# A matmul chain of eight banks finished bank by bank, with VectorE's work and the loads put in the order of its results

**Trace summary.** The page is one execution under the profiler, slowest core; times in us unless marked ns, Lnnn a source line. Parts: engine busy times, 40 slices in busy tenths (PEclk is TensorE's granted clock), DMA queues, the critical chain, the costliest instruction groups (busy, mean ns, idle before and its releaser), DMA issues.

```text
span 633.1 us, 7035 instructions; the slowest of 8 cores (622.4 to 633.1 us)
## 1 busy us (share of the span) xinstructions
PE 568.9 (90%) x2560; PEld 252.0 (40%) x2560; DVE 328.4 (52%) x284; ACT 281.4 (44%) x236; POOL 142.3 (22%) x189
## 2 busy tenths in 40 slices
PE   1879999999999999999999992789999999997960
PEld 0324444444444444444444441334444444443420
DVE  0324400002777776677777641364665666566861
ACT  3052013235776777777777710423433334342332
POOL 1105020001300000100000000423545444455542
PEclk9979999999999999999999997879999999999975
DMA  8999981002682322232230238653435664334421
GB/s 177 168 301 163 176 128 21 1 1 34 84 133 34 40 44 34 34 49 34 35 44 7 67 68 297 189 166 95 124 60 135 150 160 122 100 84 128 132 88 67
DMA packets 42306, 62.89 MB, mean 99 GB/s; under 512 B 19616, under 2 KB 19616, under 8 KB 42144
## 3 DMA queue, kind: packets, MB, share of 16 engines
q1 hardware_dynamic: 31760, 43.52, 24.2%
q0 software_dynamic: 10368, 18.88, 20.3%
q10 hardware_dynamic: 144, 0.04, 0.1%
HBM read 68.72 MB, written 8.39 MB: 122 GB/s over the span
## 4 chain that ended last, share of the span: by engine, by line
PE 74%; DMA 9%; DVE 6%; ACT 3%; issue 3%; POOL 2%; SPq 2%; DVEq 0%; POOLq 0%; ACTq 0%
PE psB L205 22%; PE psA L205 22%; PE psA L246 11%; PE psB L285 6%; PE psB L302 5%; DMA A<-x 4%; DMA A<-Wffn 4%; PE psA L196 3%; PE psB L196 3%; DVE A L413 2%; POOL A L776 1%; DVE A L433 1%; DMA A<-Wxf 1%; DVE A L405 1%; POOL stat_sb L763 1%
## 5 line engine op out<-in xcount | busy, mean ns | idle before, releaser
L205 PE MATMUL psB<-A 128*128 128x512 bf16 x640 | 141.4, 379 | 0.0
L205 PE MATMUL psA<-A 128*128 128x512 bf16 x640 | 141.4, 379 | 0.0
L246 PE MATMUL psA<-A 128*128 128x512 bf16 x448 | 102.4, 383 | 13.1 <-DVE A L398 13.1
L205 PEld LDWEIGHTS psA<-A 128*128 128x128 bf16 x640 | 62.6, 98 | 75.5
L205 PEld LDWEIGHTS psB<-A 128*128 128x128 bf16 x640 | 62.6, 98 | 75.5
L246 PEld LDWEIGHTS psA<-A 128*128 128x128 bf16 x448 | 44.1, 99 | 67.3 <-issue 15.5
L370 DVE TENSOR_TENSOR A<-A 128x2048 f32<-128x2048 f32 x16 | 36.7, 2293 | 52.1 <-ACT A L532 52.1
L285 PE MATMUL psB<-A 128*128 128x512 bf16 x240 | 57.2, 394 | 6.2 <-DVE A L405 3.8
L302 PE MATMUL psB<-A 128*128 128x512 bf16 x240 | 57.0, 393 | 5.4 <-DMA A<-A 5.4
L542 ACT ACTIVATE A<-A,dvec_sb 128x512 bf16<-128x512 f32 x32 | 22.6, 719 | 82.6 <-DVE A L398 82.5
L365 DVE TENSOR_SCALAR A<-A,dvec_sb 128x2048 f32<-128x2048 f32 x16 | 20.6, 1286 | 73.0 <-ACT A L527 72.8
(11 more groups left out here) (63 smaller groups left out, 520.2 us busy)
## 6 DMA issues: line engine op xcount, KB each, us to landing
A<-x SPq DMA_DIRECT2D x16, 512.0 KB, 11.2
A<-x SPq DMA_DIRECT2D x32, 256.0 KB, 3.6
A<-xn SPq DMA_DIRECT2D x16, 512.0 KB, 4.7
out<-A SPq DMA_DIRECT2D x16, 512.0 KB, 5.0
A<-Wffn SPq DMA_DIRECT2D x8, 512.0 KB, 9.2
A<-Wxf POOLq DMA_DIRECT2D x8, 256.0 KB, 7.9
A<-Wxb POOLq DMA_DIRECT2D x8, 256.0 KB, 11.2
A<-Wgxf POOLq DMA_DIRECT2D x8, 256.0 KB, 3.8
```

Of the source, the lines that this page charges most:

```text
L205: last = e.matmul(ps[:, t * 512:(t + 1) * 512], wt[:, k * 128:(k + 1) * 128], mv[:, k * 2048 + t * 512: k * 2048 + (t + 1) * 512], start=k ...
L246: mm = e.matmul(ps, a4[:, c:c + 128], hv[:, k * 2048 + t * 512: k * 2048 + (t + 1) * 512], start=d == 0 and k == 0, stop=d == 1 and k == C ...
```

**Timings so far.**

| what | value |
|---|---|
| median of 3 runs | 635.37 us (635.29 to 637.94) |
| the profiled execution, its own time | 634.78 us |
| its span on the slowest core (6) | 633.1 us |
| spans of the 8 cores | 622.4 to 633.1 us |
| mean granted clock of the cores | 0.959 to 0.970 |
| PE busy | 568.9 us (90%) |
| DVE busy | 328.4 us (52%) |
| ACT busy | 281.4 us (44%) |
| share of PE in the chain that ended last | 74% |

**Reference program.**

```python
def _rglru(x, a_logit, Wx, bx, Wgx, bgx, Wga, bga, Wo, bo, reverse):
    x = x @ Wx + bx
    gate_x = sigmoid(x @ Wgx + bgx)
    a = sigmoid(x @ Wga + bga) * sigmoid(a_logit)
    h = linear_scan(a, sqrt(1.0 - a * a) * (gate_x * x), reverse)   # along the rows
    return h @ Wo + bo

def attn(x):
    xg = gelu(x)
    y = (_rglru(xg, *fwd, reverse=False) + _rglru(xg, *bwd, reverse=True)) / 2 + x
    return gelu(y) @ ld_W + ld_b + x

def ffn(x):
    w = (weights >= 0.0) * 2.0 - 1.0          # signs
    return clip(x @ w.T * scale + bias, -100.0, 100.0)

x = layernorm(x + attn(x))
x = layernorm(x + ffn(x))
```

**Change tried.** PE finishes banks 0 and 1 after scan 16 and takes the backward half of units 2 to 7 a whole unit at a time, where it had done 7 of 8 matmuls of all eight units and then the last one of each. VectorE no longer makes four sign blocks and scales `ldbh` ahead of `y(0)`; it does `y(0)` to `y(4)`, scales `ldbh`, does `y(5)` to `y(7)`, and makes the signs in pairs between later steps, the last pair after `x1(1)`. `ldbh` gets a load and a semaphore of its own; the loads of the FFN weights `wt` are put behind those of `xd` and `xa` that go with the units. The bytes loaded are the same.

```diff
--- before.py
+++ after.py
@@ -133,6 +133,7 @@
     d_xd = [sem(f"d_xd{i}") for i in range(8)]
     d_xa = [sem(f"d_xa{i}") for i in range(4)]
     d_wt = [sem(f"d_wt{i}") for i in range(4)]
+    d_ldb = sem("d_ldb")
     d_rows = sem("d_rows")
     d_out = [sem(f"d_out{i}") for i in range(4)]
     s_const = sem("s_const")
@@ -256,11 +257,13 @@
             half5(u, 0, range(CH), bank(u), 0)
         e.wait_ge(d_wob, 128)
         e.wait_ge(s_h, 15)
-        for u in range(CH):
+        for u in range(2):
             half5(u, 1, range(CH - 1), bank(u), 0)
         e.wait_ge(s_h, 16)
-        for u in range(CH):
+        for u in range(2):
             half5(u, 1, [CH - 1], bank(u), 0).then_inc(s_p5, 1)
+        for u in range(2, CH):
+            half5(u, 1, range(CH), bank(u), 0).then_inc(s_p5, 1)
 
 
         def u5(u):
@@ -436,23 +439,29 @@
             e.tensor_scalar_mul(st("nm2", i), st("sum2", i), -1.0 / D).then_inc(s_n2, 1)
 
 
-        for k in range(4):
-            signs(k)
-        e.wait_ge(d_rows, 16)
+        for u in range(5):
+            y(u)
+        e.wait_ge(d_ldb, 16)
         e.tensor_scalar_mul(ldbh, ldbh, 0.5).then_inc(s_ldbh, 1)
-        for u in range(CH):
+        for u in range(5, CH):
             y(u)
-        for k in range(4, CH):
-            signs(k)
 
         y(8)
         r1(0)
+        signs(0)
+        signs(1)
         y(9)
         x1(0)
         y(10)
+        signs(2)
+        signs(3)
         r1(1)
+        signs(4)
+        signs(5)
         y(11)
         x1(1)
+        signs(6)
+        signs(7)
         scaled(0)
         y(12)
         r2(0)
@@ -653,25 +662,26 @@
         e.wait_ge(s_h, 16)
         for u in range(4, 8):
             xd(u)
-        wt(0)
-        wt(1)
+        e.dma_start(ldbh, rows_hbm.ap()[:, 0:D]).then_inc(d_ldb, 16)
         xa(0)
         xa(1)
-        e.dma_start(rows_ap, rows_hbm.ap()).then_inc(d_rows, 16)
-        wt(2)
-        wt(3)
         for u in range(8, 12):
             e.wait_ge(s_y, u - 7)
             xd(u)
+        for k in range(4):
+            wt(k)
+        e.dma_start(rows_ap[:, D:3 * D], rows_hbm.ap()[:, D:3 * D]).then_inc(d_rows, 16)
         e.wait_ge(s_y, 8)
         xa(2)
         xa(3)
-        for k in range(4, CH):
+        for k in range(4, 6):
             wt(k)
         xd(12)
         xd(13)
         xt(0)
         xa(4)
+        wt(6)
+        wt(7)
         xd(14)
         xd(15)
         xt(1)
```

**After the run.** The edit saved 1.2% of the run time.

The kernel after takes 629.48 us, the median of 4 runs (628.15 to 630.59). Against the kernel before the ratio is 0.9882, with a 95% interval from 0.9860 to 0.9905. That is 1.2% less: 5.9 us by the medians and 7.5 by the ratio. The forecast was 18 us less, with a range of 613.5 to 623.5 us: the kernel is faster, as forecast, but by less than half of it. The profiled execution took 630.59 us. Executions in which the cores of one die ran at a lower granted clock and took 7% longer or more, such as one of the kernel before at 681.72 us, are left out of every time and ratio here.

The account below looks back on a forecast made before the run. The prediction took TensorE to be held by VectorE, and VectorE by loads, where the change acts. Of 23 us on TensorE's path 5 stay, so 635.4 - 18 = 617.4 us; it predicted 617.5 us, range 613.5 to 623.5.

Parts of the forecast that it names:

- VectorE's late start held TensorE: After the last scan: TensorE idles 13.1 us from 384.5 because y(0) stands behind four sign blocks with weights landing up to 395.
- five terms: TensorE's path from its backward half to the first FFN product: waits and low clock of 23 us in all.
- 405.5 as forecast: Start of the first FFN product after six units at 3.5 us each, where it was 428.5 us.
- the last sign block would be the next limit: Before the first FFN product: the last sign block can hold it back, a wait of about 3 us.
- finishing the banks one by one pays: After the last scan: banks full from about 374 us, one every 1.7 us; y(7) ends near 385, unit 8 without gap.
- the bytes ahead of the last sign block: Load queue: about 11 MB since 374 us, 2.1 MB in 10 us, the remaining 8.9 at 370 GB/s, ending at 408.
- 2 to 3 us of low clock: After the wait for the last sign block: a unit or so at half clock, costing 2 to 3 us.
- The prediction's own way to the other side: Late weights hold in-order VectorE, y and r1; load waits return, clock stays halved: 23 us given back, 636 us; slower 0.01.

**Why the prediction was right about the side and wrong about the size.**

**The main cause of the measured outcome.** The change takes 22.9 us of waiting and low clock off TensorE in the first column tile and puts 17.4 us of new ones before the first FFN product, so that some 5.5 us remain in the profiled spans and 1.2% in the timed runs (ratio 0.9882, 0.9860 to 0.9905). The new wait is for the last of the eight sign blocks, and two holds in a row make it late. The first is GpSimd: it runs its additions to the residual rows 2 and 3 ahead of the reciprocal deviation of row block 0, those rows land at 404 us, and `x1(0)`, which VectorE has ahead of six of the eight sign blocks, is held for 9.4 to 11.7 us on every core. With GpSimd's two reciprocals alone put ahead of those additions the kernel took 625.51 us where it took 629.48, and 7.9 to 11.3 us of the wait were left. The second is the bytes in the load queue: with 3 MB of loads moved behind the FFN weights as well it took 620.00 us. The same move of loads with GpSimd's old order was not tried, so how the gain divides is shown in this order only.

**What was right.**
- That VectorE's late start held TensorE. The prediction summed five terms, 13.1 + 1.6 + 2.4 + 3.0 + 2.9 us (the wait before unit 8, its low clock, two shorter waits, and a second unit at a low clock), and said the change would clear all of them. It did: on the slowest core after, unit 8 (the first unit of the second column tile) starts without a gap, no unit up to the first FFN product is at a low clock, and the sixth and last unit before that product ends at 406.75 us, which is 405.5 as forecast and 1.2 for a scan that ended that much later.
- That the last sign block would be the next limit: it ended 0.3 us before the first FFN product began, on core 1.
- That finishing the banks one by one pays: without the new bank order the kernel took 631.79 us (ratio 0.9942, 0.9921 to 0.9963), so the bank order is worth about half of the gain. VectorE's order and that of the loads were not tried apart.

**The step that failed.** The prediction took the bytes ahead of the last sign block as the only thing that could hold it: it "needs all that is queued ahead", its weights land at 408 us, and about 3 us of waiting and 2 to 3 us of low clock remain. The wait measured 15.3 us on the slowest core and 10.5 on the best; the low clock behind it measured 2.1 us, as forecast. The bytes were counted and the waits between engines were not. What the runs showed in its place, in the order in which one hides the next:

1. *GpSimd's order*, not looked at in the prediction at all. In the trace of before `x1(0)` waited only 1.8 us for GpSimd, as these rows of core 6 show, the two additions and `x1(0)`:

```profile
409.50 4.65 POOL L756 TENSOR_TENSOR A<-A 128x1024 f32<-128x1024 f32 x2 [7.80 <-DMA A<-xn]
...
421.36 0.81 DVE L413 TENSOR_SCALAR A<-A,stat_sb 128x1024 bf16<-128x1024 f32 x1 [1.79 <-POOL stat_sb L763]
```

   The additions were over at 414.15 us and `x1(0)` ran at 421.36. The change makes `x1(0)` due about 23 us earlier, near 398 us, and brings the rows for the additions only 5 us earlier, at 404. Loading the scale and bias rows behind them moved the rows 3.6 us forward and the time to 627.02 us, with the same bytes ahead of the last sign block.
2. *The bytes, mis-sized.* The estimate had 2.1 MB in the first 10 us and 370 GB/s after them, 9.5 MB by 404 us. The trace after shows this, by stretches of 10 us on core 1 (busy time of each engine, granted clock, DMA share, GB/s):

```profile
374.00:384.00 10.00, 10.00 (x48) 4.53 (x47) 3.36 (x5) 4.78 (x6) 0.00 (x0) 1.00 0.83 185
384.00:394.00 10.00, 9.89 (x47) 4.34 (x45) 4.16 (x6) 2.78 (x4) 4.67 (x2) 1.00 0.98 300
394.00:404.00 10.00, 10.00 (x49) 4.51 (x47) 2.48 (x6) 1.96 (x3) 0.00 (x0) 1.00 0.99 360
```

   That is 8.45 MB, 1.05 MB or about 3 us short, although the DMA share was 0.98 and more in the last 20 us. And the bytes cost more than their transfer, because the transpose of `x1(0)`, which stands among them, is issued slowly into a full queue and the next weights stand behind it: 5.3 to 8.2 us of issue with GpSimd's order changed, 1.3 us with 3 MB less ahead.

3. *A conflict of VectorE and GpSimd.* Once neither of the above holds them, the last two sign blocks meet GpSimd's two additions: 5.58 us for both where 1.29 is the time alone, in one and the same kernel on different cores. The Trainium skill, page "SBUF — State Buffer", section "SBUF: two separate sides", says that the two engines share a port pair as an exclusive lock: a GpSimd instruction, or a VectorE instruction in a 2-port perf mode or with two SBUF inputs, holds it from start to end and blocks the other. The trace agrees in size: a sign block of 0.69 us took up to 2.83 beside an addition of 2.35. No run shows in which mode the sign block ran, so the lock as the cause is argued; that the two slow each other is shown. In the kernel after this does not occur (all sign blocks take 0.68 to 0.70 us). It appeared as soon as GpSimd's order was changed; there the last sign block still waited for its weights behind it, and only with the weights sooner did the conflict set the time.
4. *The place of the last signs.* Behind `y(11)` and `x1(1)` they cannot end before 3.5 us after the sixth unit, whatever the loads do. This term stood in the diff and was missed. It is read from the cores without the conflict; that moving these signs forward would free the 3.5 us was not tried.

With all but the last two out of the way the kernel took 620.00 us, 17 us less than before by the ratio (0.9732). That this comes close to the 18 us forecast is partly luck: its slowest core still lost 7.75 us of waiting and 2.4 us of low clock, 10.1 us where the forecast left 5, and its last scan ended 2.0 us earlier than in the profile of before. The terms of what could be gained were sized well, as the kernel after shows by losing none of them; the waits that a new order creates were not followed through.

**The prediction's own way to the other side** was that late weights hold VectorE and the old waits return at each pair of signs. That is not what happened: over all eight sign blocks VectorE waited 5.1 us for weights on the slowest core after (29.1 before). It was held by `x1(0)`.

**What to carry to other kernels.**

When work is moved forward, go through every in-order program that it waits for, also on engines that had slack, and ask what stands ahead of the instruction that releases it and when that can run. Here GpSimd, 23% busy, held VectorE and through it TensorE, 90% busy, though the rows it waited for came no later than before. When work moves forward by 20 us, recount the bytes that must land by its new due time with the mean rate of the stage, and not with the rate of its full slices: 282 GB/s over 30 us here, where the forecast came to 9.5 MB or 317. And a wait that has the same length on all cores to a tenth of a microsecond, while transfers differ by several, is set by the order of instructions or by engines that meet, and not by loads: the 7.1 us on seven cores, with the bias rows moved last, were about 3.5 of order and 3.6 of VectorE and GpSimd slowing each other.

**What the runs showed of the hardware.**

- The issue of a DMA transpose took 1.3 us on SyncE's queue when little was outstanding and 5.3 to 8.2 us over the cores when 3 MB more stood ahead, and it held back the loads behind it. A single plain load issued around that stretch took 0.3 to 0.8 us.
- A VectorE sign block (one f32 input, bf16 output) of 0.69 us took up to 2.83 us beside a GpSimd addition of 128x1024 f32, and GpSimd's pair of additions took 5.08 to 5.62 us where 4.64 is its time alone. A `y` step (128x512, one input from PSUM) kept its 0.69 us beside such an addition.
- TensorE's clock: idle for 15.3 us, it started again at a granted clock of 0.50 (1.2 GHz) and took 5.68 us for 16 matmuls instead of 3.62. After 3.5 us of idling core 5 ran at full clock (3.61 us) and core 2 in the same kernel did not (4.93 us). The length of the gap alone does not tell in the kernel before either: 1.7 us lost after 2.53 us of idling on core 0 and 2.9 after 2.97 on core 6, none after 2.42 on core 6, after 3.02 on core 7 and after 3.46 on core 1.
- The Trainium skill, page "DMA: Bandwidth & Descriptors", section "Where 436 GB/s comes from", gives about 358 GB/s per core as the limit for loads from HBM. The traces do not bear it out as a ceiling over stretches of 10 us: core 1 of the kernel after had 360 GB/s from 394 to 404 us, with single slices of 1.375 us up to 407, but core 2 of the same execution had a mean of 386 from 395 to 405 us.
